# Feed-forward rows of a cross-attention block retiled from four tiles of 112 to three of 128 and a folded one of 64

## The chip, the cores and the metric

The kernel runs on all 8 cores of one Trainium2 chip; each core computes two of the 16 batch entries and the cores do not talk to each other. The metric is the device time of the slowest core in microseconds (us). The kernel before takes 174.5 us (median of 3 runs, 174.49 to 174.51).

## The reference

A block of two sublayers, each with a residual. Per core there are B = 2 batch entries of LQ = 224 query rows of width D = 512, so 448 rows, and 750 context rows of width 384 per entry.

```python
x = x + xattn(layernorm(x), ctx)      # 4 heads of 128, softmax over 750 keys, Wo, + bo
y = layernorm(x)
g = act_quant(y) @ weight_quant(w_gate).T          # 512 -> 2048
u = act_quant(y) @ weight_quant(w_up).T            # 512 -> 2048
h = square(relu(g)) * u
x = x + act_quant(h) @ weight_quant(w_down).T      # 2048 -> 512
```

`act_quant` scales each row by 127 over its largest absolute value and rounds; `weight_quant` scales a whole matrix by its mean absolute value and rounds to -1, 0 or 1. So the feed-forward needs, for each row, the largest |h| over all 2048 columns before a single h can be quantised.

## The kernel before, in words

TensorE's work is a list of units, `SEQ`, written out by hand. Unit j fills the PSUM slot j % 4 (four slots of two banks), and may start once unit j - 4 has been read out. The kinds are: `K`, `V`, `Q` (projections), `XT` (transpose of the normalised rows), `S` (scores of a head for 112 queries), `T` (transpose of the probabilities), `PV` (probabilities times values of a head), `O` (output projection of 112 rows), `WS` (sum of |w| of one weight matrix), `XQ` (transpose of 112 quantised rows), `G` (gate and up columns), `HT` (transpose of quantised h on TensorE) and `D` (down projection of a tile of rows). The numbers in a unit's name are batch entry, head or tile, and part: `("PV", 1, 3)` is head 3 of entry 1, `("O", 1, 1)` the second 112 rows of entry 1, `("G", 2, 3)` the last 512 of 2048 columns of feed-forward tile 2. Attention runs in split precision, so ScalarE copies a result's high part (`hi`) and VectorE then its low part (`lo`), and the next matmuls wait for both.

The order on ScalarE and VectorE is set by `SEQ` and the table `PLAN`: for unit u the engine first does the steps of `PLAN[engine][u]`, and then its part of reading out u, each engine strictly in order. For a `G` unit ScalarE does relu and square into one of three buffers `r` (L750, L752) and VectorE multiplies with the up half (L882, `product_done`). For an `XQ` unit ScalarE copies to `xqT` (L742, `xqT_done`). Steps of the table that matter here: `("sum"|"round"|"cut", m, p)` are the weight quantisation of piece p of matrix m (about 2 us each on ScalarE), `("rows", b)` the row quantisation of entry b, `("peak", ...)` the largest |h| of some columns, `("scale", i)` a tile's scales (`row_steps`), `("quantise", i, c)` a 512-column chunk of h, and `("convert", ...)` the step that subtracts the rounding constant after a transpose.

The feed-forward has 4 tiles of QR = 112 rows. A tile has 4 `G` units; each has 4 steps over the contraction with a gate and an up matmul, 128 x 112 stationary and 512 moving columns. Tiles 0 to 2 of quantised h are transposed by DMA (`dma_start_transpose`, issued by SyncE once all four chunks are quantised), tile 3 by TensorE in two `HT` units. `D` is 16 matmuls of 512 columns; in the last tile it is split in 384 and 128 columns so that the first part is stored early. The residual sum stays in `x1`, in the 112-row layout that attention leaves it in, and is stored from there.

```python
for j, u in enumerate(SEQ[H:], H):
    wait_operands(*u)          # G of tile b, first chunk: xqT_done >= b + 1
    wait_slot(j)               # the reader of unit j - 4
```

Of the kernel before, what the change touches and what calls it, by code (L numbers as in the profile page):

```python
# [31 lines left out]
BANK = 512  # L32
# [10 lines left out]
TILES = B * QT  # L43
FT = FF // 128

CHUNKS = FF // D
HALVES = 2
# [4 lines left out]
FIRST = 3 * D // 4  # L52

BY_DMA = tuple(range(TILES - 1))

# [67 lines left out]
def out_tile(b, q):  # L123
# [6 lines left out]


# [17 lines left out]
        ("T", 0, 2, 1): [("round", GATE, 3)],
        ("S", 1, 0, 0): [("sum", UP, 0)],  # L150
        ("K", 1, 3): [("sum", UP, 1)],
        ("PV", 0, 3): [("sum", UP, 2)],
        ("S", 1, 1, 0): [("sum", UP, 3)],
        ("S", 1, 1, 1): [("round", UP, 0)],
# [3 lines left out]
        ("PV", 1, 0): [("sum", DOWN, 2), ("normalise", 1, 2, 1), ("guess", LN2[0])],  # L158
        ("S", 1, 3, 0): [("sum", DOWN, 3)],
        ("PV", 1, 2): [("normalise", 1, 3, 1), ("normalise", 1, 3, 0)],  # L160
        ("PV", 1, 3): [("round", DOWN, 2)],
        ("XQ", 1): [("round", DOWN, 1)],
        ("G", 0, 2): [("cut", DOWN, 1), ("cut", DOWN, 3), ("guess", LN2[1])],
        ("G", 2, 2): [("quantise", 0, 0)],
        ("G", 2, 3): [("quantise", 0, 3)],
        ("G", 3, 0): [("quantise", 1, 1), ("quantise", 1, 2)],
        ("G", 3, 1): [("quantise", 1, 3)],
        ("G", 3, 3): [("quantise", 2, 2)],
        ("D", 3): [("quantise", 2, 0), ("quantise", 2, 1), ("quantise", 3, 1), ("convert", 3, 1)]},
    "vector": {  # L170
# [91 lines left out]
def build_program(nc):  # L262
# [13 lines left out]
    with ExitStack() as ctx:  # L276
# [1048 lines left out]
```

## Time and profile before

| | |
|---|---|
| median of 3 runs | 174.5 us |
| the profiled execution | 174.86 us |
| its span, first to last instruction, slowest core | 173.1 us (the eight: 171.7 to 173.1) |
| TensorE matmuls busy | 166.6 us (96%) |
| VectorE, ScalarE, GpSimd busy | 136.3 us (79%), 126.7 us (73%), 7.9 us (5%) |
| granted TensorE clock | 0.998 to 1.000 on all cores |
| 128 matmuls of `G` units | from 119.0 to 154.9 us, among the last of attention |
| `D` and `HT` units | from 154.9 to 170.1 us |

The profiled execution is 0.36 us above the median, and its span 1.76 us below its own time. Matmuls overlap: a row's duration includes the filling and emptying of the array, and what a matmul costs in a stream is the distance to the next one's start. Shares of busy time are therefore no measure of TensorE's reserve; the idle times and the distances of starts are.

### The profile page before, as it was taken

The numbers are of one execution on the slowest core, as the hardware profiler recorded it, in microseconds if no ns is written. First come the engines' busy times: TensorE is split into PE (matmuls) and PEld (weight loads), VectorE is DVE, ScalarE is ACT, GpSimd is POOL, SyncE is SP. The second block draws the span as 40 slices with busy tenths as digits, with TensorE's granted clock in tenths as the row PEclk, the third lists the DMA queues.
The fourth block names the chain that finished last, engine by engine and source line by source line (L and its number), as shares of the span: only waits on it lengthen the run. The fifth ranks groups of instructions, "written<-read, shape, count | busy, mean of one in ns | idle before, by whom it ended". The sixth has DMA issues, their size and how long they took to land.

```text
span 173.1 us, 2665 instructions; the slowest of 8 cores (171.7 to 173.1 us)
## 1 busy us (share of the span) xinstructions
PE 166.6 (96%) x1005; PEld 132.8 (77%) x1005; DVE 136.3 (79%) x268; ACT 126.7 (73%) x192; POOL 7.9 (5%) x11
## 2 busy tenths in 40 slices
PE   6999999989999999999999999989999999999993
PEld 2688878869999999899788778987776666666572
DVE  1352898679989798792999599988899999998932
ACT  3453787787987787899797688995998788994120
POOL 1000300000430000000000000500000000000000
PEclk9999999999999999999999999999999999999999
DMA  4899999999000006997009996000000000453341
GB/s 133 193 293 273 340 324 324 310 232 248 25 0 0 0 4 201 275 292 267 0 0 250 292 311 227 0 0 6 0 0 0 4 2 0 105 100 57 79 135 58
DMA packets 12300, 23.18 MB, mean 134 GB/s; under 512 B 6240, under 2 KB 6848, under 8 KB 10752
## 3 DMA queue, kind: packets, MB, share of 16 engines
q1 hardware_dynamic: 12288, 23.02, 46.3%
q8 instruction: 8, 0.13, 0.3%
q14 instruction: 4, 0.03, 0.1%
HBM read 20.72 MB, written 0.92 MB: 125 GB/s over the span
## 4 chain that ended last, share of the span: by engine, by line
PE 61%; DVE 14%; ACT 12%; DMA 7%; issue 4%; DVEq 0%
PE slot L1013 12%; PE slot L1189 7%; DMA arrived<-in_wffn 5%; PE slot L1096 4%; PE slot L1159 4%; ACT hq L667 3%; PE slot L1282 3%; PE slot L1063 3%; DMA hqT<-hq 2%; ACT unused L653 2%; PE slot L1137 2%; PE slot L1148 2%; ACT r L750 2%; PE slot L1142 2%; PE slot L1138 2%
## 5 line engine op out<-in xcount | busy, mean ns | idle before, releaser
L653 ACT ACTIVATE unused<-arrived 128x2048 int8<-128x2048 f32 x12 | 22.9, 1912 | 3.6 <-DMA arrived<-in_wffn 3.6
L1189 PE MATMUL slot<-gate_cut,xqT 128*112 128x512 bf16 x64 | 24.3, 380 | 0.0
L1189 PE MATMUL slot<-up_cut,xqT 128*112 128x512 bf16 x64 | 24.2, 379 | 0.0
L983 DVE TENSOR_TENSOR turned_lo<-slot,turned_hi 125x672 fp32r<-125x672 f32 (+1 forms) x20 | 15.6, 805 | 2.7 <-ACT turned_hi L737 2.6
L732 ACT ACTIVATE probs<-slot,negmax 112x750 f32<-112x750 f32 x16 | 14.1, 883 | 2.5 <-DVE negmax L970 2.2
L970 DVE TENSOR_REDUCE negmax<-slot 112x1 f32<-112x750 f32 x16 | 14.6, 930 | 0.3
L1096 PE MATMUL slot<-arrived,hqT 128*112 128x512 bf16 (+2 forms) x80 | 14.4, 337 | 0.2 <-DVE hqT L915 0.2
L737 ACT ACTIVATE turned_hi<-slot 125x672 fp32r<-125x672 f32 (+1 forms) x20 | 13.2, 695 | 0.6 <-PE slot L1159 0.3
L1096 PEld LDWEIGHTS slot<-arrived,hqT 128*112 128x112 bf16 x80 | 9.2, 130 | 4.8 <-issue 0.3
L1167 PE MATMUL slot<-turned_hi,v_lo 125*128 125x224 f32 x48 | 11.6, 284 | 1.0 <-ACT turned_hi L737 0.7
L983 DVE TENSOR_TENSOR k_lo<-slot,k_hi 128x750 fp32r<-128x750 f32 x8 | 7.4, 932 | 6.4 <-ACT k_hi L737 6.4
L1189 PEld LDWEIGHTS slot<-gate_cut,xqT 128*112 128x112 bf16 x64 | 8.3, 130 | 5.3
L1159 PE MATMUL slot<-ident,probs 112*125 112x112 f32 x96 | 12.1, 272 | 0.2 <-DVE wscale L844 0.2
L750 ACT ACTIVATE r<-slot 112x512 f32<-112x512 f32 x16 | 9.4, 589 | 3.9 <-PE slot L1189 3.8
L1189 PEld LDWEIGHTS slot<-up_cut,xqT 128*112 128x112 bf16 x64 | 8.3, 130 | 5.2
L1013 PE MATMUL slot<-wV_hi,kv_lo 128*125 128x512 f32 x30 | 12.0, 399 | 0.0
L1013 PE MATMUL slot<-wV_lo,kv_hi 128*125 128x512 f32 x30 | 11.8, 395 | 0.0
L1013 PE MATMUL slot<-wV_hi,kv_hi 128*125 128x512 f32 x30 | 11.8, 394 | 0.0
L1148 PE MATMUL slot<-k_lo,q_hi 128*112 128x512 f32 (+1 forms) x32 | 11.1, 347 | 0.7 <-issue 0.7
L1159 PEld LDWEIGHTS slot<-ident,probs 112*125 112x125 f32 x96 | 11.3, 189 | 0.5 <-issue 0.4
L1168 PE MATMUL slot<-turned_hi,v_hi 125*128 125x224 f32 x48 | 11.2, 273 | 0.0
L882 DVE TENSOR_TENSOR h<-slot,r 112x512 f32<-112x512 f32 x16 | 10.8, 684 | 0.1
(145 smaller groups left out, 421.7 us busy)
## 6 DMA issues: line engine op xcount, KB each, us to landing
arrived<-in_wffn SPq DMA_DIRECT2D x12, 1024.0 KB, 12.6
kv_raw<-in_kvT SPq DMA_DIRECT2D x4, 375.0 KB, 11.8
wQ_raw<-in_wqT SPq DMA_DIRECT2D x1, 1024.0 KB, 13.1
wO_raw<-in_woT SPq DMA_DIRECT2D x1, 1024.0 KB, 16.5
xln<-in_x SPq DMA_DIRECT2D x2, 448.0 KB, 12.7
x<-in_x SPq DMA_DIRECT2D x2, 448.0 KB, 16.6
wK_raw<-in_wkT SPq DMA_DIRECT2D x3, 256.0 KB, 6.1
wV_raw<-in_wvT SPq DMA_DIRECT2D x3, 256.0 KB, 9.6
```

The lines of the kernel that those rows point to most:

```text
L653: nc.scalar.activation(unused[:], arrived[:, p, :], ACT.Abs, accum_out=sums[:, m, p:p + 1])\
L732: nc.scalar.activation(probs[:, u[2] % 2, u[3], :], psum[slot][0:QR, WIDE], ACT.Exp, bias=negmax[:, i:i + 1], accum_out=rowsum[:, i:i + 1] ...
L737: nc.scalar.activation(hi, src, ACT.Copy, scale=factor).then_inc(hi_done, 1)
L750: nc.scalar.activation(r[:, n % GATES, :], psum[slot][0:QR, 0:D], ACT.Relu).then_inc(relu_done, 1)
L970: nc.vector.tensor_reduce(negmax[:, i:i + 1], psum[slot][0:QR, WIDE], AX.X, ALU.max, negate=True)\
L983: ins = nc.vector.tensor_tensor(lo, src, hi.bitcast(fp32), ALU.subtract)
L1013: last = nc.tensor.matmul(to, a, c, start=start and n == 0, stop=stop and n == passes - 1)
L1096: return nc.tensor.matmul(u[0:QR, into], hqT[:, i, t, :], wd[:, t * D // PIECE, t % (PIECE // D), columns], start=t == 0, stop=t == FT - 1)
L1148: nc.tensor.matmul(to, q_hi[:, h_, rows], k_lo[:, h_, keys_at], start=True, stop=False)
L1159: last = nc.tensor.transpose(u[0:KR, at:at + QR], probs[:, h_ % 2, q, t * KR:(t + 1) * KR], ident[0:QR, 0:QR])
L1167: nc.tensor.matmul(to, v_lo[:, t, head], pt_flat[0][:, t], start=t == 0, stop=False)
L1189: last = nc.tensor.matmul(u[0:QR, n * BANK:n * BANK + D], xqT[:, b, k, :], side(m, k, a[0]), start=k == 0, stop=k == KD - 1)
```

## The change

The 448 rows of a core are cut into three tiles of FR = 128 rows and a last one of 64. The last tile uses the 128 output partitions twice (`SIDES` = 2): partitions 0 to 63 hold its rows for one half of the columns, partitions 64 to 127 the same rows for the other half. It has two `G` units instead of four, each with 16 matmuls that have 64 stationary columns, gate and up, side by side; its `D` has 32 matmuls of 256 moving columns, again by sides. Its row maximum is taken on each side, swapped over by two small copies and combined. The residual rows and their scale are moved by DMA from the 112-row layout into the new one (`relaid`, `relaid_last`: 3 DMAs for entry 0 and 7 for entry 1, issued by SyncE ahead of the transposes), and are added to and stored from there. A 128-row tile needs rows of two `XQ` units, the first one `XQ` 0 and 1, the second 0 to 2, and the third up to 3 (`turned_for`). `SEQ` and `PLAN` are written anew throughout; no attention unit is added or dropped. The split of the last `D` into 384 and 128 columns is gone.

```diff
-TILES = B * QT
+ROWS = B * LQ
+FR = 128
+TILES = -(-ROWS // FR)
+LAST = TILES - 1
+LR = ROWS - LAST * FR
+SIDES = FR // LR
+CHUNKS_OF = [CHUNKS] * LAST + [CHUNKS // SIDES]
...
+            for b in range(B):
+                sp.wait_ge(x1_done, max(out_tile(b, q) for q in range(QT)))
+                sp.wait_ge(cube_done, b + 1)
+                if b == 0:
+                    sp.wait_ge(units_filled, filled(("S", B - 1, H - 1, QT - 1)))
+                for q, row, n, tile, at in moves(b):
+                    source, rows, into = x1_cube[b], slice(row, row + n), slice(at, at + n)
+                    if tile < LAST:
+                        sp.dma_start(relaid[into, tile, 0:D + 1], source[rows, q, 0:D + 1]).then_inc(relaid_in[b], 16)
+                        continue
+                    for side in range(SIDES):
+                        into = slice(side * LR + at, side * LR + at + n)
+                        part = slice(side * D // SIDES, (side + 1) * D // SIDES)
+                        sp.dma_start(relaid_last[into, 0:D // SIDES], source[rows, q, part]).then_inc(relaid_in[b], 16)
+                        sp.dma_start(relaid_last[into, D // SIDES:D // SIDES + 1], source[rows, q, D:D + 1])\
+                            .then_inc(relaid_in[b], 16)
...
                 elif kind == "G":
                     for k in range(KD):
                         for n, m in enumerate((GATE, UP)):
-                            last = nc.tensor.matmul(u[0:QR, n * BANK:n * BANK + D], xqT[:, b, k, :],
-                                                    side(m, k, a[0]), start=k == 0, stop=k == KD - 1)
+                            if b < LAST:
+                                last = nc.tensor.matmul(u[:, n * BANK:n * BANK + D], xqT[:, k, tile_rows(b)],
+                                                        side(m, k, a[0]), start=k == 0, stop=k == KD - 1)
+                                continue
+                            for s in range(SIDES):
+                                last = nc.tensor.matmul(u[s * LR:(s + 1) * LR, n * BANK:n * BANK + D], xqT[:, k, tile_rows(b)],
+                                                        side(m, k, s * CHUNKS_OF[b] + a[0]), start=k == 0, stop=k == KD - 1)
...
                 if kind == "G" and a[0] == 0:
-                    pe.wait_ge(xqT_done, b + 1)
+                    pe.wait_ge(xqT_done, turned_for(b))
...
+                if i == LAST:
+                    for side in range(SIDES):
+                        mark(nc.vector.tensor_copy(other_side[side * LR:(side + 1) * LR, :],
+                                                   top[(1 - side) * LR:(2 - side) * LR, :]))
+                    dve.wait_ge(vchain, links[0])
+                    link(nc.vector.tensor_tensor(both_sides[:], top, other_side[:], ALU.max))
```

Of the new `SEQ`, the end (the order before has `G` 0 0 and `G` 0 1 on either side of `PV` 1 3, and `XQ` 1 between the two `O` units):

```diff
+    ("PV", 1, 1), ("T", 1, 2, 0), ("T", 1, 2, 1), ("WS", 2), ("PV", 1, 2), ("T", 1, 3, 0), ("T", 1, 3, 1),
+    ("PV", 1, 3), ("XQ", 0), ("XQ", 1), ("O", 1, 0), ("O", 1, 1), ("G", 0, 0), ("G", 0, 1), ("G", 0, 2), ("G", 0, 3),
+    ("XQ", 2), ("G", 1, 0), ("G", 1, 1), ("G", 1, 2), ("G", 1, 3), ("XQ", 3), ("G", 2, 0), ("G", 2, 1), ("G", 2, 2),
+    ("G", 2, 3), ("G", 3, 0), ("G", 3, 1), ("D", 0), ("D", 1), ("HT", 3, 0), ("D", 2), ("HT", 3, 1), ("D", 3)]
```

Three places show how rows move on the engines. First, ScalarE before, from the second cut of a down piece (L721) through the layer norm's first guess (L675, L677) to the third `XQ` copy (L742); `r` is relu (L750) and square (L752):

```order
L721 ACTIVATE arrived<-arrived 128x4x512 [waits rounded_by_vector]
L675 ACTIVATE logvar<-meanvar,eps 112x2 [waits meanvar_done]
L677 ACTIVATE rstd<-logvar 112x2 [waits log_done]
L750 ACTIVATE r<-slot 112x512 [waits units_filled]
L752 ACTIVATE r<-r 112x512 [waits relu_done]
L750 ACTIVATE r<-slot 112x512 [waits product_done,units_filled]
L752 ACTIVATE r<-r 112x512 [waits relu_done]
L750 ACTIVATE r<-slot 112x512 [waits product_done,units_filled]
L752 ACTIVATE r<-r 112x512 [waits relu_done]
L750 ACTIVATE r<-slot 112x512 [waits product_done,units_filled]
L752 ACTIVATE r<-r 112x512 [waits relu_done]
L742 ACTIVATE xqT<-slot 128x448 [waits units_filled]
```

ScalarE now, from the same guess (L729, L731) to the third `XQ` copy (L796), with the cut of a down piece (L775):

```order
L729 ACTIVATE logvar<-meanvar,eps 112x2 [waits meanvar_done]
L731 ACTIVATE rstd<-logvar 112x2 [waits log_done]
L804 ACTIVATE r<-slot 128x512 [waits units_filled]
L806 ACTIVATE r<-r 128x512 [waits relu_done]
L775 ACTIVATE arrived<-arrived 128x4x512 [waits rounded_by_scalar]
L804 ACTIVATE r<-slot 128x512 [waits units_filled]
L806 ACTIVATE r<-r 128x512 [waits relu_done]
L804 ACTIVATE r<-slot 128x512 [waits units_filled]
L806 ACTIVATE r<-r 128x512 [waits relu_done]
L804 ACTIVATE r<-slot 128x512 [waits product_done,units_filled]
L806 ACTIVATE r<-r 128x512 [waits relu_done]
L796 ACTIVATE xqT<-slot 128x4x112 [waits units_filled]
```

A cut that stood ahead of the guess now stands behind the first `G` unit's square, and the `XQ` copy behind four `G` units, and no `G` unit of the next tile may start without it.

Second, TensorE before, ahead of the last attention head's `PV`: transposes of probabilities (L1159) with an `XQ` unit (L1184) between them, and the first two rows of the first `G` unit:

```order
L1159 MATMUL slot<-ident,probs 125x112 x6
L1184 MATMUL slot<-ident_112,xq 128x112 x4
L1159 MATMUL slot<-ident,probs 125x112 x6
L1189 MATMUL slot<-gate_cut,xqT 112x512
L1189 MATMUL slot<-up_cut,xqT 112x512
```

TensorE now, at the same head: the end of `PV` 1 2, transposes (L1210), `PV` 1 3 (L1218, L1219, L1222), two `XQ` units (L1235) and the first row of `O` 1 0:

```order
L1222 MATMUL slot<-turned_lo,v_hi 128x224 x6
L1210 MATMUL slot<-ident,probs 125x112 x12
L1218 MATMUL slot<-turned_hi,v_lo 128x224
L1219 MATMUL slot<-turned_hi,v_hi 128x224
...
L1222 MATMUL slot<-turned_lo,v_hi 128x224 x6
L1235 MATMUL slot<-ident_113,xq 128x112 x8
L1227 MATMUL slot<-wO_lo,c_hi 112x512
```

The transposes and the matmuls that need them now stand next to each other, and no `G` unit stands on either side of `PV` 1 3. Third, the end of TensorE's program now: the last rows of `G` 3 1 (L1246), `D` 0 and 1, `HT`, `D` 2, `HT` and the last `D` by sides (L1268):

```order
L1246 MATMUL slot<-gate_cut,xqT 64x512 x2
L1246 MATMUL slot<-up_cut,xqT 64x512 x2
L1258 MATMUL slot<-arrived,hqT 128x512 x32
L1251 MATMUL slot<-ident_113,hq_136 128x128 x4
L1258 MATMUL slot<-arrived,hqT 128x512 x16
L1251 MATMUL slot<-ident_113,hq_136 128x128 x4
L1268 MATMUL slot<-arrived,hqT 64x256 x32
```

Tile 3's `G` rows come in pairs, one matmul for each side, and ahead of `D` 0 there are two such units where four units of 112 rows stood.

## Rows read from the trace of the kernel before

**Rows 1.** The page: span, and busy time by engine.

```profile
span 173.1 us, 2665 instructions; the slowest of 8 cores (171.7 to 173.1 us)
PE 166.6 (96%) x1005; PEld 132.8 (77%) x1005; DVE 136.3 (79%) x268; ACT 126.7 (73%) x192; POOL 7.9 (5%) x11
```

**Rows 2.** TensorE's idle time, from the waits: total us, times, longest.

```profile
PE slot L1167 <- ACT turned_hi L737: 0.7, 1, 0.7
PE slot L1167 <- DVE v_lo L983: 0.3, 1, 0.3
PE slot L1159 <- DVE wscale L844: 0.2, 1, 0.2
```

**Rows 3.** Stages, from the windows: length, busy us (instructions), granted clock.

```profile
118.00:130.30 12.30, 12.13 (x68) 9.10 (x69) 11.18 (x19) 10.61 (x13) 0.00 (x0) 1.00 0.01 1
137.40:154.90 17.50, 17.50 (x89) 10.60 (x87) 16.93 (x39) 15.76 (x28) 0.00 (x0) 1.00 0.19 40
```

**Rows 4.** TensorE's timeline, `G` units after the last `O`: start, duration.

```profile
130.31 0.38 PE L1189 MATMUL slot<-gate_cut,xqT 128*112 128x512 bf16 x1
130.53 0.38 PE L1189 MATMUL slot<-up_cut,xqT 128*112 128x512 bf16 x1
...
132.04 0.38 PE L1189 MATMUL slot<-gate_cut,xqT 128*112 128x512 bf16 x1
```

**Rows 5.** TensorE's timeline, `T` 1 2 and the `PV` behind it.

```profile
112.54 1.47 PE L1159 MATMUL slot<-ident,probs 112*125 112x112 f32 x12
...
114.83 0.37 PE L1167 MATMUL slot<-turned_hi,v_lo 125*128 125x224 f32 x1 [0.69 <-ACT turned_hi L737]
```

**Rows 6.** ScalarE's timeline: the guess, a `G` unit, an `XQ` copy, the last convert.

```profile
128.19 3.70 ACT L721 ACTIVATE arrived<-arrived 128x2048 bf16<-128x2048 int16 x2
132.51 0.20 ACT L677 ACTIVATE rstd<-logvar 112x2 f32<-112x2 f32 x1
137.42 0.60 ACT L750 ACTIVATE r<-slot 112x512 f32<-112x512 f32 x1 [0.47 <-PE slot L1189]
138.05 0.63 ACT L752 ACTIVATE r<-r 112x512 f32<-112x512 f32 x1
138.59 0.53 ACT L742 ACTIVATE xqT<-slot 128x448 bf16<-128x448 f16 x1
166.69 0.92 ACT L686 ACTIVATE hqT<-slot 128x896 bf16<-128x896 f16 x1 [4.87 <-PE slot L1194]
```

**Rows 7.** VectorE's timeline: `O` 1 1 read out, rows of entry 1, one tile's scales.

```profile
130.51 0.69 DVE L977 TENSOR_TENSOR x<-slot,x 112x512 f32<-112x512 f32 x1 [0.16 <-PE slot L1181]
133.76 0.16 DVE L797 SCALAR_TENSOR_TENSOR rstd<-newt,rstd 112x2 f32<-112x2 f32 x1
134.50 0.15 DVE L827 TENSOR_TENSOR xmax<-dmax,rstd 112x2 f32<-112x2 f32 x1
135.43 0.88 DVE L835 TENSOR_SCALAR xq<-xn,xscale 112x512 f16<-112x512 f32 x2
142.97 0.20 DVE L896 TENSOR_SCALAR hfac<-xcube,gate2up 112x1 f32<-112x1 f32 x1
144.05 1.21 DVE L889 TENSOR_REDUCE peak<-h 112x1 f32<-112x1024 f32 x1
```

**Rows 8.** Groups of instructions by shape: busy us, mean ns, idle before.

```profile
L882 DVE TENSOR_TENSOR h<-slot,r 112x512 f32<-112x512 f32 x16 | 10.8, 684 | 0.1
L667 ACT ACTIVATE hq<-h,hscale 112x512 f16<-112x512 f32 x9 | 6.2, 708 | 3.3 <-DVE hscale L904 3.3
L910 DVE TENSOR_SCALAR hq<-h,hscale 112x512 f16<-112x512 f32 x7 | 3.3, 479 | 0.0
L915 DVE TENSOR_SCALAR hqT<-hqT 128x1792 bf16<-128x1792 f16 x3 | 1.9, 624 | 0.7 <-DMA hqT<-hq 0.7
```

**Rows 9.** The chain that ended last: the transpose of tile 2 and the end.

```profile
157.78 4.04 DMA hqT<-hq
161.85 0.64 DVE hqT L915
...
162.63 3.63 PE slot L1096 x16
```

**Rows 10.** Timelines of TensorE, VectorE and SyncE's queue at the end.

```profile
154.89 7.07 PE L1096 MATMUL slot<-arrived,hqT 128*112 128x512 bf16 x32
166.49 3.66 PE L1096 MATMUL slot<-arrived,hqT 128*112 128x384 bf16 x32
170.28 0.34 DVE L1004 SCALAR_TENSOR_TENSOR x<-slot,ystep,x 112x128 f32<-112x128 f32 x1
170.75 0.42 SPq L557 DMA_DIRECT2D out_y<-x  x1
```

More of the change, by code:

```diff
@@ L50 @@
 GATES = 3
-FIRST = 3 * D // 4
-BY_DMA = tuple(range(TILES - 1))
+BY_DMA = tuple(range(LAST))
 WARM_UP = 11
@@ L128, with moves, moved, tile_rows @@
 LN1, LN2 = (0, 1), (2, 3)
+def moves(b):
+    found = []
+    for q in range(QT):
+        row = b * LQ + q * QR
+        end = row + QR
+        while row < end:
+            tile, at = divmod(row, FR)
+            n = min(end - row, FR - at)
+            found.append((q, row - b * LQ - q * QR, n, tile, at))
+            row += n
+    return found
+def moved(b):
+    return 16 * sum(1 if tile < LAST else 2 * SIDES for _, _, _, tile, _ in moves(b))
+def tile_rows(i):
+    return slice(i * FR, min(ROWS, (i + 1) * FR))
+def turned_for(i):
+    return (tile_rows(i).stop - 1) // QR + 1
 PLAN = {
@@ L157 @@
         ("S", 1, 2, 1): [("sum", DOWN, 1)],
-        ("PV", 1, 0): [("sum", DOWN, 2), ("normalise", 1, 2, 1), ("guess", LN2[0])],
+        ("PV", 1, 0): [("normalise", 1, 1, 1), ("sum", DOWN, 2), ("guess", LN2[0])],
         ("S", 1, 3, 0): [("sum", DOWN, 3)],
[L160 to L169, printed above, removed]
+        ("PV", 1, 2): [("normalise", 1, 3, 0), ("normalise", 1, 3, 1)],
+        ("PV", 1, 3): [("cut", UP, 0)],
+        ("G", 0, 0): [("cut", UP, 1), ("round", DOWN, 2), ("round", DOWN, 3), ("guess", LN2[1])],
@@ L170 @@
+        ("G", 0, 1): [("cut", DOWN, 3)],
+        ("G", 1, 2): [("quantise", 0, 0)],
+        ("G", 2, 0): [("quantise", 0, 3)],
+        ("G", 2, 2): [("quantise", 1, 2)],
+        ("G", 2, 3): [("quantise", 1, 1)],
+        ("G", 3, 0): [("convert", 0)],
+        ("G", 3, 1): [("quantise", 2, 0), ("quantise", 2, 3)],
+        ("D", 3): [("quantise", 3, 0), ("convert", 3, 1)]},
     "vector": {
-        ("K", 0, 1): [("low", "V", 0), ("low", "V", 1), ("stats", LN1[0], 0), ("stats", LN1[0], 1)],
@@ new lines @@
+        ("G", 0, 3): [("peak", 0, 0, 2)],
+        ("G", 1, 0): [("peak", 0, 2, 2)],
+        ("G", 1, 1): [("scale", 0), ("quantise", 0, 1)],
+        ("G", 1, 2): [("cut", DOWN, 1), ("peak", 1, 0, 2)],
+        ("G", 1, 3): [("quantise", 0, 2)],
+        ("G", 2, 0): [("peak", 1, 2, 2), ("scale", 1)],
+        ("G", 2, 2): [("quantise", 1, 3), ("peak", 2, 0, 2)],
+        ("G", 2, 3): [("quantise", 1, 0)],
+        ("G", 3, 0): [("peak", 2, 2, 2), ("scale", 2), ("quantise", 2, 2), ("quantise", 2, 1)],
@@ L223 @@
+        ("G", 3, 1): [("convert", 1), ("peak", 3, 0, 1)],
+        ("D", 0): [("peak", 3, 1, 1), ("scale", 3), ("convert", 2)],
+        ("D", 2): [("convert", 3, 0), ("quantise", 3, 1)]}}
 GPSIMD_STEPS = [
-    ("low", "V", 2), ("low", "kv", 0), ("low", "kv", 1), ("bias", 1)]
+    ("low", "O", 3), ("low", "kv", 0), ("bias", 1)]
 def steps(engine, kind):
@@ L479, in build_program @@
         hqT_in = [sem(f"hqT_in{i}") for i in BY_DMA]
-        first_filled = sem("first_filled")
-        first_done = sem("first_done")
+        cube_done = sem("cube_done")
+        relaid_in = [sem(f"relaid_in{b}") for b in range(B)]
         y_done = sem("y_done")
@@ L1092, in wait_converted @@
                 pe.wait_ge(converted_by[engine], count)
-            def down(u, i, t, columns, into):
-                return nc.tensor.matmul(u[0:QR, into], hqT[:, i, t, :], wd[:, t * D // PIECE, t % (PIECE // D), columns],
-                                        start=t == 0, stop=t == FT - 1)
             def first_values(u):
```

248 lines of the change are left out of this document (116 added, 132 removed), and 15 rows, old and new, of the table SEQ.

## The prediction

> **What bounds the kernel now.** I read the page first: TensorE is busy for 166.6 of 173.1 us and no other engine is above 79% [rows 1]. Busy time alone proves little, since durations of matmuls overlap, so I went on to the waits: TensorE's own idle time inside the program is three waits of 0.7, 0.3 and 0.2 us and one or two more of that size [rows 2]. The windows say the same of the late stages: 12.13 of 12.30 us from 118.0 on, and 17.50 of 17.50 us in the feed-forward [rows 3]. So TensorE bounds the kernel, nearly without a gap. But the reserve behind it is thin: in the second window VectorE is busy for 16.93 and ScalarE for 15.76 of the 17.50 us [rows 3]. A microsecond taken from TensorE there comes out of the end only if the other two keep up, and any order in which TensorE must wait for ScalarE costs in full.
>
> A `G` unit is 8 matmuls that start 0.216 us apart (130.31, 130.53, ... 132.04): 1.73 us [rows 4]. It costs that whatever the number of stationary columns, 112 or 128. `D` is 16 of them, 3.46 us; the last, split one took as much [rows 10].
>
> **What the change takes from TensorE.** 16 `G` units of 1.73 become 12 of 1.73 and two with 16 matmuls of 64 stationary columns. No row shows such matmuls. Upper bound of their price: each keeps the 0.216 us of [rows 4], a unit is 3.46 us, and nothing is won. Lower bound: the two sides use different halves of the array's columns and run side by side, 1.73 us a unit. The `D` of the folded tile is 32 matmuls of 256 columns: 3.46 us one after another, 1.73 side by side. I take the lower bound, since the built order alternates the sides and a matmul row already lasts 0.38 us while the next starts after 0.22 [rows 4], so the array holds more than one at a time; the upper one is a rival below. Side by side, TensorE's work shrinks by 3.46 + 1.73 = 5.2 us. That is the whole gross gain; the three full `D` units cost what they did.
>
> **Up to the end of `O` 1 1.** Call this moment t = 0; before it was 130.3, where `G` 0 2 starts [rows 4]. Two `G` units lay ahead of it and now lie behind, so without anything else it moves to 130.3 - 3.46 = 126.85. But they covered two waits. `PV` 1 3 now follows its transposes directly. The trace has the same pattern at head 2, with only a tiny `WS` between (0.1 us): TensorE idled 0.69 us for ScalarE's high part [rows 5]. So +0.8. `O` 1 0 needs the high part of `PV` 1 3 about 0.6 us after it, of which the two `XQ` units cover 0.4: +0.2. The wait of 0.23 at the transposes, which came from the `XQ` between them, goes [rows 2]. Sum: t = 0 at 127.6. The rest of attention is reordered but has the same matmuls, and the pairs that wait for each other keep about the same distance: `T` to `PV` has one to three units between in both orders for heads where it had them, and first pairs are as before. Reordering can at best remove the two waits left in [rows 2], 1.0 us, and I allow 1.5 us for a new one; I take 0.
>
> **The feed-forward, from t = 0.** Here I walk through the engines by the durations of [rows 6, 7, 8]. VectorE: adds `O` 1 1 at 0.2, as before (130.51), and has the layer norm's statistics, the centred rows and the Newton step done at 3.6 (133.76 + 0.16) [rows 7]. Before, a product of 0.6 stood between this and `xmax`; now the rows of entry 1 follow at once, 0.93 us of small steps and two `xq` of 0.44: done at 5.5.
> ScalarE: the guess ends at 2.4 (132.51 + 0.20) [rows 6]. Then relu and square of `G` 0 0, 1.16 us, to 3.5; the cut of a down piece, half of the 3.70 [rows 6], to 5.3; `G` 0 1, 0 2, 0 3 to 8.8; and only then the copy of `XQ` 2, 0.53, to 9.3. TensorE is done with `G` 0 0 to 0 3 and the transposes at 7.1. `G` 1 0 needs the copy, so **TensorE waits 2.2 us**. Before, tile 1 needed only `XQ` 1, and the third copy had a whole tile of slack.
> `G` 1 0 to 1 3 then run from 9.35 to 16.25, `XQ` 3 to 16.45. ScalarE must first do relu and square of `G` 1 3 (from 16.45 to 17.6) and then the copy, to 18.15: **TensorE waits 1.75 us** more before `G` 2 0. These two waits, 4.0 us, and the 0.8 from above are the price of rows that straddle the attention tiles.
> `G` 2 0 to 2 3: 18.2 to 25.1; the two folded units: to 28.6; `D` 0 and `D` 1: to 35.5. `D` 0 needs the first convert, now 1.9 us on ScalarE (2048 elements, as one of the pair in [rows 6]), which ends at 28.45: no wait.
>
> **Tile 2's way to `D` 2** has to be checked, as before it was what the chain passed through: the transpose by DMA took 4.04 us, the convert 0.64, and `D` 2 started at once [rows 9]. Now `G` 2 3 is filled at 25.1, its relu and square end at 26.65 (behind two quantise steps), its product at 27.3. The peak (1.13) and the scales (142.97 to 144.05, 1.08 [rows 7]) bring the scale to 29.5; VectorE's two quantise steps (0.4 each) end at 30.4, ScalarE's two (0.62 each) at 30.9, since the first convert and the relu of `G` 3 0 stand ahead of them. The transpose then has 128 rows instead of 112: 4.04 us if it doesn't matter, 4.6 if it grows with the rows. VectorE's convert (0.62 for 1792 elements [rows 8], 0.7 for 2048) ends at 35.7 or 36.3. I take 36.0: a wait of 0.3 us after the first `HT`.
> Tile 3: its last product is at 32.7, the peak at 33.4. The scales take 1.5 instead of 1.04 us for the swap of sides, so `hscale` comes at 34.9, ScalarE's quantise at 35.6. It is in time for `HT` behind `D` 1.
>
> **The end.** `D` 2 runs from 36.0 to 39.45, `HT` to 39.65. ScalarE converts 512 elements (0.92 for 896 [rows 6], so 0.6) from 39.85 to 40.45, which covers the first half of the last `D`; the second half, 0.87, ends it at 41.4. VectorE adds 256 columns, 0.2 + 0.45: 42.05. Before, from the end of VectorE's last row (170.62) to the end of the span (173.1) it was 2.5 us [rows 10]; now two stores start there one after the other, and the second is issued 0.4 later [rows 10]: 44.95, say 45.1 with the gaps. Before, the early store of 384 columns hid one of them.
> Span: 127.6 + 45.1 = 172.7, against 173.1: -0.4 us. The profiled execution was 174.86 and the median 174.5, so the forecast is 174.5 - 0.4 = **174.1 us**. Of the gross 5.2 us, 0.8 go at `PV` 1 3 and `O` 1 0, 4.0 at the two `XQ` copies less a little that TensorE would wait for tile 2 anyway, 0.3 at `D` 2, and 0.5 in the tail.
>
> **What costs nothing.** The relaying DMAs: entry 1's seven are issued from 5.5 on, 0.4 each [rows 10], to 8.5, and have landed long before `scale` 1 at 19.7 and the first transpose at 18.8 that queues behind them on SyncE. If a landing took over 10 us it would show. Four products, relus and peaks fewer on VectorE and ScalarE lengthen their pauses, not TensorE's.
>
> **A rule beside the rows.** On side by side or not: the row gives 0.216 us a matmul in a stream, whose two readings differ by 4.8 us in the end (below). The Trainium skill, in "TensorE: Matmul & The Clock Gate", Part 3 (Packing small matmuls), says that outputs at different partition groups land in different column groups and run at once, and reports 2.38x for three such tiles. By that efficiency (0.79), an estimate, a pair would take 0.27 us instead of 0.22, the folded units 0.9 us more and the last `D` 0.4: 175.4 us. No run before shows it; the trace can't tell.
>
> **Rivals.** (1) **The sides run one after another.** Each folded `G` unit is 3.46 us: `D` 0 starts at 32.05, `D` 1 ends at 38.95, and from there TensorE alone counts: 0.2 + 3.46 + 0.2 + 3.46 = 46.3, and the same 3.5 of tail plus 0.1: 49.9. Span 177.5, time 178.9: slower. For it: every matmul in the trace is spaced by its moving columns. Against: the overlap within [rows 4]. It decides as soon as a pair takes over 0.25 us. Chance 0.16. (2) **Partly side by side, or a new wait in the reordered attention**: about 1.3 us more, by the pair at 0.27 us, or by one more wait of the size of [rows 2] and a transpose at 4.6 us: 175.4. Chance 0.15. (3) **ScalarE is ahead at the two copies.** If the cut (1.85) is done while ScalarE waits for the guess, the first wait shrinks to 0.4; the engines' later steps move up with it, and tile 2 gets to `D` 2 about 1.8 us sooner: 172.3. For it: ScalarE and VectorE lose an eighth of the feed-forward's work. Against: both run strictly in order. Chance 0.17.
>
> **How the numbers follow.** The forecast has 0.52, with its own range 173.3 to 174.9 (the reordering's 1.0 and 1.5 us halved, the transpose's 0.6). A difference of 0.2% (0.35 us) is about what a measurement of this kernel can tell from none. Faster: half of the forecast's 0.52 and rival 3, 0.43. Same: 0.19. Slower: the remaining 0.09 of the forecast, rivals 1 and 2, less what falls within the bound, 0.38. The range 172.0 to 176.6 takes in the forecast and rivals 2 and 3, and leaves out rival 1 and little more.
>
> **What would show it.** Matmuls of the folded tile in pairs with nearly one start, a pair every 0.22 us, or single ones every 0.22; TensorE idle for about 2.2 us before `G` 1 0 and 1.75 before `G` 2 0, released by ScalarE's `xqT`; about 0.8 idle before `PV` 1 3; the transposes at 4.0 or 4.6 us. I am wrong if these waits are missing, if TensorE's work falls by less than 4, or if attention ends at another time than 127.6 by over 1 us.

## The result, and the profile after

The changed kernel takes 176.25 us (median of 8 executions, 175.13 to 176.77) against 174.62 us for the kernel before on the same chip: ratio 1.0088, 95% interval 1.0062 to 1.0114. It is 0.9% slower, where the forecast had 0.2% faster. Now and then an execution of any of these kernels runs with a whole die at a clearly lower clock (201 us for the kernel before), and the medians, ratios and counts below leave these out, and one of `e2` at 176.09 us, 1.7% above its fastest. The profiled execution took 176.22 us. Its page, beside [rows 1]:

```profile
span 174.4 us, 2656 instructions; the slowest of 8 cores (171.9 to 174.4 us)
PE 163.4 (94%) x997; PEld 124.5 (71%) x997; DVE 132.8 (76%) x264; ACT 129.3 (74%) x190; POOL 6.2 (4%) x10
PEclk9999999999999999999999999999999699999999
```

TensorE's busy time fell by only 3 us, and the row of granted clocks has one slice of 6 among nines. The spans and clocks by core say whose it is:

```profile
core 0: 173.0 us, clock 1.000
core 1: 171.9 us, clock 1.000
...
core 3: 171.9 us, clock 1.000
core 4: 174.4 us, clock 0.990
core 5: 172.5 us, clock 1.000
```

Seven cores stand where the eight of before stood, 171.9 to 173.0 us. Core 4 is 1.4 us behind the next, and the metric takes the slowest. Its waits, beside [rows 2] (total, times, longest):

```profile
PE slot L1241 <- ACT xqT L796: 3.6, 2, 2.0
PE slot L1218 <- ACT turned_hi L791: 1.5, 2, 0.8
```

Every core shows these two lines. The first is the pair of waits for the `XQ` 2 and `XQ` 3 copies, the second the wait at head 2 ([rows 5]) and its new twin before `PV` 1 3. What core 4 alone has comes behind the first copy. TensorE's timeline there (start, duration; in brackets the idle time before), for core 1 and then for core 4:

```profile
135.78 0.39 PE L1241 MATMUL slot<-gate_cut,xqT 128*128 128x512 bf16 x1 [2.00 <-ACT xqT L796]
136.00 0.38 PE L1241 MATMUL slot<-up_cut,xqT 128*128 128x512 bf16 x1
```

```profile
136.68 0.48 PE L1241 MATMUL slot<-gate_cut,xqT 128*128 128x512 bf16 x1 [2.00 <-ACT xqT L796]
136.95 0.63 PE L1241 MATMUL slot<-up_cut,xqT 128*128 128x512 bf16 x1
137.38 0.63 PE L1241 MATMUL slot<-gate_cut,xqT 128*128 128x512 bf16 x1
137.80 0.63 PE L1241 MATMUL slot<-up_cut,xqT 128*128 128x512 bf16 x1
...
139.94 0.54 PE L1241 MATMUL slot<-gate_cut,xqT 128*128 128x512 bf16 x1
140.32 0.38 PE L1241 MATMUL slot<-up_cut,xqT 128*128 128x512 bf16 x1
140.53 0.38 PE L1241 MATMUL slot<-gate_cut,xqT 128*128 128x512 bf16 x1
```

Both waited 2.00 us. Core 1 goes on with a matmul every 0.216 us, core 4 with one every 0.43 until 139.94, and then at 0.216 like the others. The windows of the two cores (start and end, length, busy us and instructions of TensorE, its loads, VectorE, ScalarE and GpSimd, then granted clock) give the reason:

```profile
core 1: us, PE busy (x) PEld busy (x) DVE busy (x) ACT busy (x) POOL busy (x), PEclk, DMA share, GB/s
136.70:140.50 3.80, 3.80 (x19) 1.72 (x18) 2.56 (x7) 2.25 (x4) 0.00 (x0) 1.00 0.04 6
```

```profile
core 4: us, PE busy (x) PEld busy (x) DVE busy (x) ACT busy (x) POOL busy (x), PEclk, DMA share, GB/s
136.70:140.50 3.80, 3.80 (x10) 1.40 (x11) 2.06 (x3) 0.32 (x1) 0.00 (x0) 0.55 0.11 22
```

The granted clock of this window is 0.55; from 137.20 to 139.80 it is 0.50, the level of 1.2 GHz, and the whole stretch lasts about 3.3 us. Behind the same 2.00 us of idle time, 10 matmuls start where core 1 starts 19, though both cores are "busy" for all 3.80 us. In the two cores' chains the tile's 32 matmuls read:

```profile
135.78 7.09 PE slot L1241 x32
```

```profile
136.68 8.78 PE slot L1241 x32
```

So the fall costs that core 1.7 us, and its chain carries them to the end. It does not strike each time. Over the 8 executions, 11 of 64 cores had a mean clock of 0.990, all others 0.998 or more. The 11 lie in five executions, which took 176.2 to 176.8 us. The three without one took 175.13, 175.41 and 176.36 us; in the last, core 1 had a span of 174.5 us at a clock of 1.000, so the fall is not the only thing that can make a core late. None of 216 cores in 27 executions of the kernel before (first group below) had a clock under 0.997.

The rest of core 1's program went nearly as forecast. The folded `G` units and the last stretch, beside [rows 4, 10]:

```profile
151.65 0.41 PE L1246 MATMUL slot<-gate_cut,xqT 128*64 128x512 bf16 x2
151.89 0.38 PE L1246 MATMUL slot<-up_cut,xqT 128*64 128x512 bf16 x2
152.10 0.38 PE L1246 MATMUL slot<-gate_cut,xqT 128*64 128x512 bf16 x2
...
155.23 7.08 PE L1258 MATMUL slot<-arrived,hqT 128*128 128x512 bf16 x32
162.36 0.40 PE L1251 MATMUL slot<-ident,hq 128*128 128x128 f16 x4
162.60 3.61 PE L1258 MATMUL slot<-arrived,hqT 128*128 128x512 bf16 x16
166.05 0.39 PE L1251 MATMUL slot<-ident,hq 128*128 128x128 f16 x4
166.36 1.94 PE L1268 MATMUL slot<-arrived,hqT 128*64 128x256 bf16 x32
```

Each `x2` row is a pair, one matmul of each side, and a pair starts every 0.216 us: the halves of the array run fully side by side. The last `D`, 32 matmuls, takes 1.94 us against 3.66 in [rows 10].

### The profile page after: what moved, and what is told of

Read it like the earlier page. It is cut to its first block, busy times and chain, and to the rows that moved or that the text cites. A ratio compares the mean times of both kernels' runs of the same rounds, so it can differ in the third digit from the quotient of the medians.

```text
span 174.4 us, 2656 instructions; the slowest of 8 cores (171.9 to 174.4 us)
## 1 busy us (share of the span) xinstructions
PE 163.4 (94%) x997; PEld 124.5 (71%) x997; DVE 132.8 (76%) x264; ACT 129.3 (74%) x190; POOL 6.2 (4%) x10
## 4 chain that ended last, share of the span: by engine, by line
PE 86%; ACT 9%; issue 2%; DVE 2%
PE slot L1068 19%; PE slot L1241 9%; PE slot L1258 6%; PE slot L1210 5%; PE slot L1218 3%; PE slot L1199 3%; PE slot L1338 3%; PE slot L1205 3%; PE slot L1200 3%; PE slot L1219 3%; PE slot L1222 3%; PE slot L1118 3%; PE slot L1227 2%; PE slot L1232 2%; PE slot L1228 2%
## 5 line engine op out<-in xcount | busy, mean ns | idle before, releaser
L1241 PE MATMUL slot<-gate_cut,xqT 128*128 128x512 bf16 x48 | 19.2, 401 | 3.6 <-ACT xqT L796 3.6
L1241 PE MATMUL slot<-up_cut,xqT 128*128 128x512 bf16 x48 | 19.2, 400 | 0.0
L936 DVE TENSOR_TENSOR h<-slot,r 128x512 f32<-128x512 f32 x14 | 9.6, 685 | 5.0 <-ACT r L806 5.0
L804 ACT ACTIVATE r<-slot 128x512 f32<-128x512 f32 x14 | 8.2, 584 | 6.4 <-PE slot L1241 6.4
L1218 PE MATMUL slot<-turned_hi,v_lo 125*128 125x224 f32 x48 | 11.4, 280 | 1.5 <-ACT turned_hi L791 1.5
L1241 PEld LDWEIGHTS slot<-gate_cut,xqT 128*128 128x128 bf16 x48 | 4.9, 102 | 10.1 <-ACT xqT L796 3.9
L1210 PE MATMUL slot<-ident,probs 112*125 112x112 f32 x96 | 12.1, 272 | 0.0
L1210 PEld LDWEIGHTS slot<-ident,probs 112*125 112x125 f32 x96 | 11.3, 189 | 0.1
L1219 PE MATMUL slot<-turned_hi,v_hi 125*128 125x224 f32 x48 | 11.1, 275 | 0.0
L791 ACT ACTIVATE k_hi<-slot 128x750 fp32r<-128x750 f32 x8 | 6.2, 798 | 6.1 <-PE slot L1137 3.2
L1258 PE MATMUL slot<-arrived,hqT 128*128 128x512 bf16 x48 | 10.7, 379 | 0.0
L1218 PEld LDWEIGHTS slot<-turned_hi,v_lo 125*128 125x128 f32 x48 | 9.2, 191 | 2.0 <-ACT turned_hi L791 1.8
```

Of the source, the lines that this page charges most:

```text
L791: nc.scalar.activation(hi, src, ACT.Copy, scale=factor).then_inc(hi_done, 1)
L1210: last = nc.tensor.transpose(u[0:KR, at:at + QR], probs[:, h_ % 2, q, t * KR:(t + 1) * KR], ident[0:QR, 0:QR])
L1218: nc.tensor.matmul(to, v_lo[:, t, head], pt_flat[0][:, t], start=t == 0, stop=False)
L1219: nc.tensor.matmul(to, v_hi[:, t, head], pt_flat[0][:, t], start=False, stop=False)
L1241: last = nc.tensor.matmul(u[:, n * BANK:n * BANK + D], xqT[:, k, tile_rows(b)], side(m, k, a[0]), start=k == 0, stop=k == KD - 1)
L1258: last = nc.tensor.matmul(u[:, 0:D], hqT[:, t, tile_rows(b)], down(t), start=t == 0, stop=t == FT - 1)
```

## The experiments

Eleven kernels, in three groups: `e`, `f` and `g`. Each group ran on another chip, so kernels of different groups are compared by their ratios. Ratios are to the kernel before run on the same chip (174.95, 174.67 and 175.14 us in the three groups), with 95% intervals. "Low clock" counts cores with a mean granted clock of 0.992 or less among all cores of the kernel's compared executions; "waits" are TensorE's two for `xqT` copies.

| kernel | waits, us | us | ratio | low clock |
|---|---|---|---|---|
| changed kernel | 2.0, 1.6 | 176.25 | 1.0088 [1.0062, 1.0114] | 11 of 64 |
| e1_fill | filled, 1.6 | 175.78 | 1.0049 [1.0032, 1.0066] | 0 of 88 |
| e2_xq3 | 2.0, none | 174.90 | 0.9981 [0.995, 1.0012] | 10 of 72 |
| e3_cut_xq2 | none, 1.6 | 174.47 | 0.9979 [0.9958, 1.0] | 0 of 96 |
| e4_both | none, none | 172.28 | 0.9864 [0.9835, 0.9892] | 0 of 40 |
| f1_old_att | none, none | 171.46 | 0.9811 [0.9789, 0.9832] | 0 of 32 |
| f2_serial | none, none | 173.02 | 0.9907 [0.9889, 0.9925] | 0 of 48 |
| f3_store2 | none, none | 172.17 | 0.9859 [0.9834, 0.9883] | 0 of 48 |
| f4_att_store | none, none | 171.19 | 0.9798 [0.9778, 0.9817] | 0 of 40 |
| g1_same_cols | none, none | 175.83 | 1.0047 [1.0026, 1.0068] | 0 of 56 |
| g2_att_only | 2.0, 1.6 | 176.37 | 1.0063 [1.0039, 1.0088] | 21 of 88 |
| g3_att_fill | filled, 1.6 | 174.96 | 0.9991 [0.9973, 1.0009] | 0 of 88 |

The theory after the first look at the profile: the clock's fall after the 2.0 us wait makes the loss. The rival: the clock only marks one core, and the kernel would be slower without it.

### e1_fill: TensorE kept busy in the first wait

```diff
             for j, u in enumerate(SEQ[H:], H):
+                if u == ("G", 1, 0):
+                    for _ in range(8):
+                        nc.tensor.matmul(psum[slot_of(j - 1)][:, BANK:2 * BANK], xqT[:, 0, tile_rows(0)],
+                                         side(GATE, 0, 0), start=True, stop=True)
                 wait_operands(*u)
```

> Edit: eight matmuls of 512 columns, whose result nobody reads, stand in TensorE's wait of 2.0 us before the first gate unit of tile 1; nothing else changes. Theory A (the clock): the 2.0 us of idle let the granted clock fall to half on some cores (core 4 of the profile: 0.54 and 0.56 behind the wait), which costs such a core 1.8 us, and the metric takes the slowest of eight. Then no core shows a mean clock under 0.995, the slowest core's span is 173.0 to 173.5 and the time about 175.1 us, as in the run of the changed kernel in which no core was hit (175.13). Theory B (the waits themselves and the relaying DMAs make the cores uneven, the clock is a symptom): the wait is as long as before and the time stays at 176.2 us, with cores at 174 or more. Theory C (fillers delay the real work): later than 176.2.

Eight matmuls nobody reads, and no core fell. The ratio went down by 0.4%, about 0.7 us, though nothing was taken out of the program; the two intervals just touch. But 175.78 us is not the 175.1 that theory A asked for, and 0.5% of loss stayed: the clock is a part and not the whole. The profile shows a second thing. The slowest core is core 0 at 174.0 us with full clock, and its waits name one that cores 1 to 3, at 172.0 to 172.7 us, don't have:

```profile
PE slot L1210 <- DVE probs L929: 0.8, 1, 0.8
```

Core 4 of the same execution, at 173.9 us, has 0.6 us for `v_lo` in its place, and 0.5 and 0.4 us for `kv_hi` in the first projections. The waits for `probs` and `v_lo` are in the attention. In the profiled execution of the changed kernel itself no core has either of them.

### e2_xq3, e3_cut_xq2, e4_both: the conversions moved ahead

`e2` puts `XQ` 3 right behind `G` 1 0, `e3` puts the cut ahead of the guess and `XQ` 2 ahead of `G` 0 3, `e4` does both. This is `e4` against the changed kernel:

```diff
-    ... ("G", 0, 0), ("G", 0, 1), ("G", 0, 2), ("G", 0, 3),
-    ("XQ", 2), ("G", 1, 0), ("G", 1, 1), ("G", 1, 2), ("G", 1, 3), ("XQ", 3), ("G", 2, 0), ...
+    ... ("G", 0, 0), ("G", 0, 1), ("G", 0, 2), ("XQ", 2), ("G", 0, 3),
+    ("G", 1, 0), ("XQ", 3), ("G", 1, 1), ("G", 1, 2), ("G", 1, 3), ("G", 2, 0), ...
...
-        ("G", 0, 0): [("cut", UP, 1), ("round", DOWN, 2), ("round", DOWN, 3), ("guess", LN2[1])],
-        ("G", 0, 1): [("cut", DOWN, 3)],
+        ("G", 0, 0): [("cut", UP, 1), ("round", DOWN, 2), ("round", DOWN, 3), ("cut", DOWN, 3), ("guess", LN2[1])],
```

> Edit: the transposes of the last 112 rows (XQ 3) stand behind the first gate unit of tile 1 instead of behind its fourth; the first wait is left. The wait of 1.58 us before the first unit of tile 2 goes. Theory A: the first wait still lets the clock fall on some cores, so the scatter from 174 to 175 us of single cores stays; the gain is what ScalarE gains, which was itself idle for 1.4 us behind that wait: time 174.8 to 175.1 us. Theory B (the end of the feed-forward is set by tile 2's way through VectorE and the DMA transpose, not by TensorE): under 0.5 us of gain, 175.8 or more.

> Edit: the cut of the last down piece stands ahead of the layer norm's guess on ScalarE instead of behind the first gate unit, and XQ 2 ahead of the fourth gate unit of tile 0 instead of behind it. The wait of 2.0 us should shrink to one of about 0.5 us, at the fourth gate unit (for the product of the first). Theory A: 1.4 us of wait and all clock drops go: time 173.7 to 174.0 us. Theory B: only the 1.4 us go from the median, 174.8 us, and single cores with a low clock stay.

> Edit: both moves, of XQ 3 and of XQ 2 with the cut. If the two waits add up and nothing behind them binds: 172.4 to 172.8 us, faster than the kernel before by 1%. If tile 2's way to its down projection (its scales, the quantise steps, 4.0 us of DMA transpose, the convert) binds once TensorE is no longer late: no better than the edit of XQ 2 alone, 173.5 to 174 us, with TensorE idle before the third down unit.

The three kernels separate the waits from the clock. `e2` keeps the 2.0 us wait and has low clocks on 10 of 72 cores, at 174.90 us as theory A had it. `e3` keeps the 1.6 us wait and has none on 96, but its 174.47 us lie between its two theories (173.7 to 174.0 and 174.8): the falls went, but less was won than theory A put on them. `e4`, at 172.28 us, is 0.1 us below the range of its first theory (172.4 to 172.8), so the way of tile 2 does not bind yet. With both waits gone the kernel is 1.4% faster than before, 3.9 us (2.2%) faster than the changed one. In `e3` and `e4`, in place of the 2.0 us a wait of 0.7 us is left, now for VectorE's product:

```profile
PE slot L1240 <- DVE h L935: 0.7, 1, 0.7
```

### f1_old_att: the attention in its old order

On `e4`: the order of TensorE's units up to the last transposes, and of the work of ScalarE, VectorE and GpSimd beside them, as in the kernel before; the cuts and roundings placed to suit.

```diff
 SEQ:  units up to ("T", 1, 3, 1) in the order of the kernel before, the tail as in e4
 PLAN: as before up to there, then
+        ("PV", 1, 3): [("round", DOWN, 2)],
+        ("G", 0, 0): [("round", DOWN, 1), ("cut", DOWN, 1), ("cut", DOWN, 3), ("guess", LN2[1])],
```

> The kernel with both conversions moved ahead (XQ 3 behind G 1 0, the cut of DOWN 3 ahead of the guess and XQ 2 ahead of G 0 3: median 172.3 us in its undisturbed runs, 0.9864 of before, slowest core 170.4 us and median core 169.4), but with the order of the attention of the kernel before, up to the last transposition of attention, and with the rounding and cutting of DOWN and UP placed to suit. Theory: the reordered attention, with its 0.8 us wait of PV 1 3 for the turned values and single waits of 0.6 to 1.1 us that some cores have and others not, is what still costs: the slowest core falls by 0.5 to 0.8 us, to 169.6 to 169.9, and the time to 171.5 to 171.8 us. Rival: the order of the attention is worth nothing, since what is won there is paid back by DOWN and UP being cut later, in front of G 0 0: 172.1 to 172.5 us. A third way: cutting later makes TensorE wait for the first folded or the first full units, over 172.8 us.

0.8 us, the upper end of what was expected: the attention's order, with the plans that belong to it, costs that much. What it does can be read core by core. In the profile of `e4` cores 2, 4 and 6 have an extra wait of 0.6, 0.7 and 0.3 us for `v_lo` and spans of 170.0, 170.3 and 169.5 us; among the five without it only core 0 comes above 169.0, with 169.3 us. Core 4's longest:

```profile
106.37 0.37 PE L1217 MATMUL slot<-turned_hi,v_lo 125*128 125x224 f32 x1 [0.73 <-DVE v_lo L1046]
```

In the profile of `f1` no core has it, and the eight spans are 168.6 to 169.4 us. The median over cores moves little (169.4 to 169.25 us over all executions), the slowest core of an execution by 0.8 us (170.4 to 169.6). Which of the moved steps makes VectorE late for some cores wasn't tried.

### f2_serial: one side after the other

```diff
-                    for k in range(KD):
+                    for s, k in [(s, k) for s in range(1 if b < LAST else SIDES) for k in range(KD)]:
                         for n, m in enumerate((GATE, UP)):
```

> The same kernel with both conversions moved ahead (172.3 us), where in the two G units of the folded tile all four contractions of the first side stand ahead of those of the second, so that two neighbouring matmuls fall on the same 64 columns of TensorE. Prices working side by side by itself; D of the folded tile stays alternating. Theory: on the same columns a matmul follows the last one in 0.43 us and each folded G unit takes twice as long, 32 pairs instead of 32 single starts: 2 units longer by 3.5 us each on TensorE (7.0 against 3.5), so 179.0 to 179.5 us. Rival: neighbours overlap by whatever columns they use because the weights are loaded ahead, and the time is that of the kernel it was made from, 172.0 to 172.6 us. A value between, near 175.8 us, would mean a start every 0.32 us.

Neither: +0.7 us instead of +7 or 0. (The 7 us was also a slip: 32 matmuls of both units one by one are 6.9 us, 3.4 more than side by side.) TensorE's timeline of core 7 shows how. Rows of one matmul, then rows of two, then of one again:

```profile
150.84 0.40 PE L1243 MATMUL slot<-gate_cut,xqT 128*64 128x512 bf16 x1
151.08 0.38 PE L1243 MATMUL slot<-up_cut,xqT 128*64 128x512 bf16 x1
151.30 0.38 PE L1243 MATMUL slot<-gate_cut,xqT 128*64 128x512 bf16 x1
151.51 0.38 PE L1243 MATMUL slot<-up_cut,xqT 128*64 128x512 bf16 x1
151.73 0.41 PE L1243 MATMUL slot<-gate_cut,xqT 128*64 128x512 bf16 x2
...
154.16 0.41 PE L1243 MATMUL slot<-up_cut,xqT 128*64 128x512 bf16 x2
154.41 0.38 PE L1243 MATMUL slot<-gate_cut,xqT 128*64 128x512 bf16 x1
```

The second side's first matmul is the ninth of the program, and by these counts it runs beside the fifth: after four starts on one half of the columns, the other half takes work from four places further on. 4 single, 12 double and 4 single starts are 20 x 0.216 = 4.3 us, against 3.5 for 16 pairs. So this order costs 0.7 us, and most of the sharing stays; what the sharing itself is worth needs the next kernel.

### g1_same_cols: both sides on the same columns

```diff
-                                last = nc.tensor.matmul(u[s * LR:(s + 1) * LR, n * BANK:n * BANK + D], ...
+                                last = nc.tensor.matmul(u[0:LR, n * BANK:n * BANK + D], ...
```

(on `f2`; the second side's products are written over the first side's, so that half of the last tile's hidden columns is left out, and the kernel only prices the matmuls)

> Leaves out part of the computation: in the two G units of the folded tile the second side's products are written over the first side's, on the same 64 columns of TensorE and the same 64 partitions, so nothing may overlap; the second side of the hidden values of those 64 rows is not computed. Order of the 32 matmuls as in the serial kernel, whose units took 4.3 us together because the second side's matmuls ran beside the first side's from the fifth on. Theory: on the same columns a matmul starts 0.216 us after the last and 32 of them take 6.9 us, 3.4 us more than the 3.57 us of both units side by side: time 172.3 + 3.4 = 175.5 to 176.0 us. Rival: the second G unit's work is bound by ScalarE's and VectorE's part already, which stands behind it, so that less than half arrives at the end, 173.5 to 174.5 us.

As expected: 32 starts 0.216 us apart from 150.63 to 157.34 us, and 175.83 us. Against `e4` that is 1.83% or 3.2 us, for 3.4 us on TensorE. It is the price that the first rival of the prediction put on serial sides of the two `G` units, 3.46 us, and the chain hands nearly all of it through.

### f3_store2 and f4_att_store: the tail

```diff
+            act.wait_ge(y_done, TILES)
+            nc.scalar.dma_start(out[tile_rows(LAST), D // SIDES:D], relaid_last[LR:FR, 0:D // SIDES]).then_inc(y_stored, 16)
```

(and the same store taken off SyncE's queue; `f4` is `f1` with it)

> The same kernel with both conversions moved ahead (172.3 us), but the store of the second side of the last tile is issued by ScalarE's queue instead of as the second one on SyncE's. Theory: the two issues stand one behind the other at the end, and the time falls by 0.2 to 0.4 us, to 171.9 to 172.1 us. Rival: the stores end together anyway or the wait of the other engine for the scaled rows takes it back: 172.2 to 172.5 us.

> The old order of the attention and the store on ScalarE's queue together, on the kernel with both conversions moved ahead. Theory: the two add up, 171.2 to 171.5 us, 0.980 to 0.982 of before. Rival: one of them is worth nothing, 171.7 to 172.1 us; both nothing, 172.3 us.

0.1 us on `e4`, where 0.2 to 0.4 were expected, and 0.25 us on `f1`, both inside the intervals: inconclusive for the store by itself. `f4`, at 171.19 us where 171.2 to 171.5 were expected, is the fastest kernel of the study, 2.0% faster than before and 2.9% faster than the changed kernel.

### g2_att_only and g3_att_fill: the two causes on the changed kernel itself

`g2` is the changed kernel with the attention as in `f1`, but with the cut of DOWN 3 behind the guess and the `XQ` units where the change has them; `g3` has the eight matmuls of `e1` as well.

```diff
 g2:   as f1_old_att, with
+        ("G", 0, 0): [("round", DOWN, 1), ("cut", DOWN, 1), ("guess", LN2[1])],
+        ("G", 0, 1): [("cut", DOWN, 3)],
```

> The changed kernel with one thing undone: the order of the attention and of the work of the engines beside it is that of the kernel before, up to the last transposition, and the rounding and cutting of DOWN and UP placed to suit; XQ 2 and XQ 3 stay where the change has them and the cut of DOWN 3 stays behind the guess, so the waits of 2.0 and 1.6 us stay. Theory: the order of the attention is the second part of the loss, 0.8 us as in the pair of kernels with the conversions ahead (172.28 against 171.46): ratio to before 1.003 to 1.006 where the changed kernel has 1.0088, with the granted clock fallen on some cores of some executions as there. Rival: the attention's order matters only where the later waits are gone: 1.008 to 1.010.

> The same, with the eight unread matmuls ahead of G 1 0 that keep TensorE busy in its 2.0 us wait. Theory: the two parts of the loss together, clock and attention's order, are all of it, and what is left is about the forecast's 174.1 less its errors: 174.6 to 175.0 us against 174.95 of before on the chip of the first four runs, ratio 0.998 to 1.001, no core at a lower clock. Rival: something else costs as well, the ratio stays at 1.003 to 1.005 as with the eight matmuls alone.

`g3` is level with the kernel before, 0.9991, as expected. Both causes together are all of the loss. `g2` alone still has the clock's fall, on 21 of 88 cores; in its profile five cores at once:

```profile
core 3: 174.6 us, clock 0.990
core 4: 172.1 us, clock 1.000
core 5: 174.0 us, clock 0.990
core 6: 172.2 us, clock 1.000
```

Removing one cause while the other sets the slowest core shows little: 1.0088 to 1.0063, within the intervals and between the two ranges expected, where the same edit under full clock gave 1.0049 to 0.9991. So the two sizes depend on which cause is taken out first. The clock first gives 0.7 us for it and 1.0 for the attention's order; the order first gives 0.4 for it and 1.3 for the clock (1.0063 to 0.9991). What the runs fix is the sum, 1.7 us.

## Why the prediction was wrong

**What held.** The walk from t = 0, on core 1, where VectorE adds `O` 1 1 at 126.71, so t = 126.5:

| step | forecast | core 1 |
|---|---|---|
| wait before `PV` 1 3 | 0.8 | 0.8 |
| wait before `G` 1 0, its end | 2.2, t + 9.35 | 2.00, t + 9.3 |
| wait before `G` 2 0 | 1.75 | 1.58 |
| a pair of folded matmuls | 0.22 | 0.216 |
| `D` 0 | t + 28.6 | t + 28.7 |
| scale of tile 2 | t + 29.5 | t + 29.5 |
| transposes by DMA | 4.04 or 4.6 | 3.8 to 4.3 |
| `D` 2 | t + 36.0 | t + 36.1 |
| end of the span | t + 45.1 | t + 45.4 |

t itself is 126.5 on core 1 and 127.4 on core 4 (VectorE's add at 127.61), against 127.6. Core 1 is one of the early cores, while the forecast was drawn from the latest core of before; the late one to set beside it is core 0, at full clock. VectorE's add on core 0 and on core 1:

```profile
127.84 0.68 DVE L1041 TENSOR_TENSOR x<-slot,x 112x512 f32<-112x512 f32 x1
```

```profile
126.71 0.68 DVE L1041 TENSOR_TENSOR x<-slot,x 112x512 f32<-112x512 f32 x1
```

On core 0 that is t = 127.6, as forecast, and a span of 173.0 us where 172.7 was put. The cores differ from the start: the first `L1124` matmul starts at 7.94 us on core 0 and at 7.10 on core 1. Behind t all seven undisturbed cores take 45.3 to 45.4 us, 0.2 to 0.3 more than the walk.

The relaying DMAs landed 1.9 to 2.7 us after their issue on core 1 (up to 3.4 on core 0) and no engine's wait names them. Their issues took 0.6 us each where 0.4 was put. `D` 2 came at the forecast time, but core 1's chain reaches it through tile 3's `hscale` and quantise step (161.58 to 162.30), not through tile 2's transpose, whose convert ended at 162.45, before `D` 2 at 162.60. The scales of tile 3, from `hfac` to `hscale`:

```profile
159.96 0.20 DVE L952 TENSOR_SCALAR hfac<-relaid_last,gate2up 128x1 f32<-128x1 f32 x1
...
160.38 0.33 DVE L961 COPY other_side<-hmax 64x1 f32<-64x1 f32 x2
...
161.39 0.16 DVE L968 SCALAR_TENSOR_TENSOR hscale<-hrec,hfac 128x1 f32<-128x1 f32 x1
```

are 1.6 us where 1.5 was put. Rival 1 fell with the pairs. Rival 2 had two halves: the pair at 0.27 us didn't come, but its "new wait in the reordered attention" did, on single cores, as the second miss below. Rival 3 didn't happen by itself. Its price was 172.3 us, 0.987 of before, with the first wait nearly gone and the second kept; `e3`, the edit nearest to it, measured 0.9979. `e4`, which takes out both, measured 0.9864; that this agrees with rival 3's price is luck. One sum is wrong as it stands: the list that closes the walk, 0.8, 4.0, 0.3 and 0.5, is 5.6 us and more than the gross 5.2, so it would give a loss. The walk from row to row, which the 174.1 comes from, does not have this fault.

**What failed, first.** The step "these two waits, 4.0 us, and the 0.8 from above are the price". It costed a wait as idle time and stopped there. Behind the 2.0 us wait the granted clock also fell to its lower level on 11 of 64 cores, 1.7 us more for the core that the profile shows; since one core of eight is enough, five executions of eight had it. Filling the wait measures the term: 1.0088 to 1.0049 in `e1`, 0.7 us, and 1.0063 to 0.9991 in `g3`, 1.3 us. No row of before shows it, as the longest of the waits in [rows 2] is 0.7 us; it should have stood among the bounds as the unknown price of an idle TensorE.

**Second.** The step on the attention, "reordering can at best remove ...; I take 0". Under full clock its size is 1.0 us (`e1` to `g3`, 1.0049 to 0.9991) or 0.8 us (`e4` to `f1`): inside the bound of 1.5, and set to 0 for no reason in a row. It argued from TensorE's order, but the waits that the profiles of `e1` and `e4` show came from VectorE, whose plan was rewritten as well, and they fall on some cores only. Which rewritten step makes them stays open. The forecast walked through one core; the time is that of the slowest of eight, and an order which is on average as good (core medians 172.4 us before and after) can still be 1 us worse in that.

With both causes out, `g3` stands at 0.9991 where the forecast's 174.1 of 174.5 is 0.9977: the terms left over were within 0.25 us. Added to it, the 1.7 us of both turn a small gain into a loss; the forecast's distance from zero, 0.4 us, was smaller than what either could cost.

**The price of a pair.** The pairs run at 0.216 us; by 2.38x for three tiles, the estimate from the Trainium skill ("TensorE: Matmul & The Clock Gate", Part 3) was 0.27 us and 175.4 us. The trace disagrees with that estimate: two tiles of 64 columns with 512 moving columns share with no loss in the pairs of 151.65 to 154.91 us above.

## What to carry to other kernels

Price a wait of the engine that bounds the kernel twice: the idle time, and what the engine does after it. Here a wait of 2.0 us could cost 3.7; eight unread matmuls in it bought 0.4%, and converting the next tile's input earlier, so that neither wait opened, 2.2%. When two causes each hit the slowest core, take out both before you size either. When a kernel runs on many cores and the slowest counts, look at every core's waits after a reordering, since one that comes and goes on single cores is in the time and not in the median core. And fold small tiles with the two sides alternating: of 5.2 us of gross gain here 3.3 (0.9811) arrived in `f1`, where waits of 0.8 us before `PV` 1 3 and 0.6 us before a `G` unit still stand against it.

## What the runs showed of the hardware

- The granted clock fell after an idle stretch of 2.0 us of TensorE on 42 of 224 cores (changed kernel, `e2`, `g2`), and on none of 272 whose longest late stretch was 1.6 us (`e1`, `e3`, `g3`). The two stretches stand in different places of the program, so this does not show that the length alone decides. Where it fell, matmuls of 512 columns started every 0.43 us instead of 0.216 for about 3.3 us. Several cores may fall in one execution, or none.
- In `f2` TensorE started a matmul on free columns beside one four places earlier, ahead of the three between, which waited for their own columns: 32 matmuls in 20 starts of 0.216 us, against 32 starts on the same columns (`g1`). Sharing did not need neighbours here.
- A 128-row transpose by DMA took 3.8 to 4.3 us (three of core 1), where those of 112 rows took 3.7 to 4.0: with 14% more rows the median rose from 4.0 to 4.3, by 7%.
